# Strassen block products in the z projections of an fp32 graph-attention kernel

### What is the reference?

```python
z_l = x @ W_lang.T;  z_g = x @ W_grav.T;  v = x @ W_V.T
zn  = z_l / max(norm(z_l), 1e-8)
A_l = max(zn @ zn.T, 0) * not_eye
d2  = max(sq + sq.T - 2 * z_g @ z_g.T, 0)            # sq = sum(z_g * z_g)
A_g = exp(-d2 / (2 * sigma**2)) * not_eye
K   = w_l * rownorm(A_l * adj) + (1 - w_l) * rownorm(A_g * adj)
out = layernorm(x + (K @ v) @ W_O.T)
```

### Which lines change?

The two groups of rows and the two halves of the features form a 2x2 block matrix B; the two halves of a weight's input and output features form A. Per weight, z is then seven block products of sums in Winograd's form instead of eight. In the names of the code: P1 = A11 B11, P2 = A12 B21 (unchanged operands, `z_first`), P7 with S3 and T3, P6 with S2 and T2, P4 with A22 and T4, P5 with S1 and T1, P3 with S4 and B22. Each product is 4 units (2 weights x 2 row blocks) of 2 chunks x 3 matmuls, 24 matmuls of 512 columns, 168 in all. Each sum S and T is formed in float32 and split into hi and lo again; results are combined by additions.

The sums 128x512 (2 chunks by 256 columns for S, one chunk for T): S3 (x2) and T3 (x2) on VectorE; S1, S2, S4, T2, T4, T1 (x2 each) on GpSimd, and four more additions of 128x512 there for P5 + P7. VectorE gets 12 additions of PSUM or SBUF blocks (`u2`, `z21`, `z22`, `z12`, of 4 each). The c jobs now come directly behind P2, ahead of P7. The order of TensorE becomes:

```diff
             warm_up(3, 17)
             z_first()
-            for j in range(DC):
-                z_job(0, GRAV, j)
-            z_job(1, LANG, 0)
+            c_jobs()
+            seventh()
+            sixth()
+            fourth()
             grams(0)
-            for j in range(1, DC):
-                z_job(1, LANG, j)
-            for j in range(DC):
-                z_job(1, GRAV, j)
-            c_job(0)
+            fifth()
+            third()
             grams(1)
-            for i in range(1, DC):
-                c_job(i)
             for t in range(TILES):
                 v_job(("v", 0, t))
```

Loads are issued with fewer waits, the weights' left output halves first, and W_V and W_O (all 2 MB) go ahead of the right halves and of group 1's xT:

```diff
+            for c in range(DC):
+                if c > 0:
+                    sp.dma_start(x_stage[0][:, c, :], xT[0, c]).then_inc(x_loaded[0][c], 16)
+                    sp.dma_start(w_stage[LANG][:, c, HALVES[0]], wT_lang[c][:, HALVES[0]]).then_inc(w_loaded[LANG][c], 16)
+                sp.dma_start(w_stage[GRAV][:, c, HALVES[0]], wT_grav[c][:, HALVES[0]]).then_inc(w_loaded[GRAV][c], 16)
+            for c in range(DC):
+                sp.dma_start(w_stage[VAL][:, c, :], w_v[c]).then_inc(w_loaded[VAL][c], 16)
+                sp.dma_start(w_stage[OUT][:, c, :], wT_o[c]).then_inc(w_loaded[OUT][c], 16)
```

GpSimd's new work:

```diff
+            def s_sum(m, w):
+                staged = w_stage[w]
+                if m == 1:
...
+                    pool.tensor_tensor(staged[:, *A21], staged[:, *A21], staged[:, *A22],
+                                       ALU.add).then_inc(s_sum_ready[1], 1)
+                elif m == 2:
+                    pool.wait_ge(a22_lo_ready, w + 1)
+                    pool.wait_ge(s_sum_ready[1], w + 1)
+                    pool.tensor_tensor(staged[:, *A22], staged[:, *A22], staged[:, *A11],
+                                       ALU.subtract).then_inc(s_sum_ready[2], 1)
...
+            def t_sum(m, k):
+                out_ = t_sum_of[m][:, k, :]
+                if m == 2:
+                    pool.wait_ge(t_sum_ready[3], k + 1)
+                    pool.wait_ge(h_lo_ready[0], DC)
+                    pool.tensor_tensor(out_, t_sum_of[3][:, k, :], x_stage[0][:, k, :],
+                                       ALU.add).then_inc(t_sum_ready[2], 1)
...
+            def fifth_and_seventh(u):
+                w, jj = UNITS[u]
+                pool.wait_ge(p5_copied, u + 1)
+                pool.wait_ge(p7_copied, u + 1)
+                pool.tensor_tensor(zT[1][w][:, 2 + jj, :], zT[1][w][:, 2 + jj, :], zT[1][w][:, jj, :],
+                                   ALU.add).then_inc(p57_ready, 1)
+            for w in (LANG, GRAV):
+                s_sum(1, w)
+            for w in (LANG, GRAV):
+                s_sum(2, w)
+            for m in (2, 4, 1):
+                for k in range(2):
+                    t_sum(m, k)
+            for w in (LANG, GRAV):
+                s_sum(4, w)
...
             norms(0)
+            for u in range(len(UNITS)):
+                fifth_and_seventh(u)
             norms(1)
```

VectorE's order from the end of the W_V and W_O splits on:

```diff
+            for w in (LANG, GRAV):
+                s_sum(w)
+            for w in (LANG, GRAV):
+                s_part(3, w)
+            for w in (LANG, GRAV):
+                a22_part(w)
+            t_sum(0)
+            t_part(3, 0)
+            t_sum(1)
+            c_part(0)
+            t_part(3, 1)
+            for i in range(1, DC):
+                c_part(i)
+            for w in (LANG, GRAV):
+                s_part(2, w)
+            for k in range(2):
+                t_part(2, k)
...
             cosines(0)
+            cosines_T(0)
+            z22(0)
+            z22(1)
+            z12(0)
             distances(0)
+            z12(1)
+            z22(2)
+            z12(2)
+            z22(3)
+            z12(3)
             gravity(0)
             factors(0)
...
             squared_norms(1)
             cosines(1)
+            direct_kT(0)
+            cosines_T(1)
             distances(1)
```

and what TensorE waits for ahead of P6 and of each group's grams:

```diff
+            def sixth():
+                pe.wait_ge(t_lo_ready[2], 2)
+                for u, (w, jj) in enumerate(UNITS):
+                    pe.wait_ge(s_lo_ready[2], w + 1)
+                    pe.wait_ge(lo_written, u + 1)
+                    for k in range(2):
+                        last = three(side_banks[u], quarter(w, S_PLACE[2], k, jj), right(2, k), start=(k == 0))
+                    last.then_inc(p_filled[6], 1)
...
             def grams(g):
-                pe.wait_ge(hi_written, HI_COUNT["z", g, GRAV, DC - 1])
                 for w in (LANG, GRAV):
+                    for ready in ((z11_ready, z21_ready), (z12_ready, z22_ready))[g]:
+                        pe.wait_ge(ready, 2 * w + 2)
+                    pe.wait_ge(u2_ready, 3 + g)
```

More of the change, by code:

```diff
@@ L31, in adj_resnorm @@
     assert P == 2 * N and ROWS == D == 512 and GROUPS == 2 and DC == TILES
-    order = [("z", g, w, j) for g in range(GROUPS) for w in (LANG, GRAV) for j in range(DC)]
-    order += [("c", i) for i in range(DC)]
+    UNITS = [(w, jj) for w in (LANG, GRAV) for jj in range(2)]
+    order = [("c", i) for i in range(DC)]
     order += [("v", 0, 0), ("v", 0, 1), ("v", 0, 2), ("v", 0, 3), ("v", 1, 0),
@@ L63, in adj_resnorm @@
         gram_banks = [bank_[:, :, :, :].rearrange("p t w n -> p (t w n)") for bank_ in gram]
[L64 to L76, removed]
+        side_banks = [spare_bank[:, :], aux[:, :], gram_banks[0], gram_banks[1]]
+        ring_banks = [bank_[:, :] for bank_ in ring]
+        SUM_BANK = [side_banks[0], side_banks[1], ring_banks[0], ring_banks[1]]
+        BANK = {("c", i): side_banks[i] for i in range(DC)}
+        BANK |= {("v", 0, t): ring_banks[(t + 2) % RING] for t in range(TILES)}
+        BANK |= {("v", 1, 0): ring_banks[2], ("v", 1, 1): ring_banks[3], ("v", 1, 2): ring_banks[0],
+                 ("v", 1, 3, 0): ring_banks[3][:, 0:HALF], ("v", 1, 3, 1): ring_banks[0][:, 0:HALF],
+                 ("out", 0, 0): gram_banks[0], ("out", 0, 1): spare_bank[:, :],
+                 ("out", 0, 2): aux[:, :], ("out", 0, 3): gram_banks[1],
+                 ("out", 1, 0): ring_banks[1], ("out", 1, 1): ring_banks[2], ("out", 1, 2): gram_banks[0],
+                 ("out", 1, 3, 0): spare_bank[:, 0:HALF], ("out", 1, 3, 1): aux[:, 0:HALF]}
+        BEFORE_IN_BANK = {("v", 1, 0): ("v", 0, 0), ("v", 1, 1): ("v", 0, 1), ("v", 1, 2): ("v", 0, 2),
+                          ("v", 1, 3, 0): ("v", 1, 1), ("v", 1, 3, 1): ("v", 1, 2)}
         stage = [sb(f"stage{i}", [P, DC, D]) for i in range(4)]
-        W_SLOT, XT_SLOT, ROWS_SLOT = (0, 2, 0, 1), (1, 3), (2, 3)
+        XT_SLOT, ROWS_SLOT = (1, 3), (2, 3)
         rows = [stage[s] for s in ROWS_SLOT]
@@ L151, in adj_resnorm @@
         ring_filled = sem("ring_filled")
+        a22_hi_ready = sem("a22_hi_ready")
+        a22_lo_ready = sem("a22_lo_ready")
+        s_sum_ready = {m: sem(f"s_sum_ready{m}") for m in (1, 2, 3, 4)}
+        s_hi_ready = {m: sem(f"s_hi_ready{m}") for m in (1, 2, 3, 4)}
+        s_lo_ready = {m: sem(f"s_lo_ready{m}") for m in (1, 2, 3, 4)}
+        t_sum_ready = {m: sem(f"t_sum_ready{m}") for m in (1, 2, 3, 4)}
+        t_hi_ready = {m: sem(f"t_hi_ready{m}") for m in (1, 2, 3, 4)}
+        t_lo_ready = {m: sem(f"t_lo_ready{m}") for m in (1, 2, 3, 4)}
+        p_filled = {m: sem(f"p_filled{m}") for m in (1, 2, 3, 4, 5, 6, 7)}
+        p1_lang_copied = sem("p1_lang_copied")
+        p1_grav_copied = sem("p1_grav_copied")
+        z11_ready = sem("z11_ready")
+        z12_ready = sem("z12_ready")
+        z21_ready = sem("z21_ready")
+        z22_ready = sem("z22_ready")
+        u2_ready = sem("u2_ready")
+        p7_copied = sem("p7_copied")
+        p5_copied = sem("p5_copied")
+        p57_ready = sem("p57_ready")
         hi_written = sem("hi_written")
@@ L169, in adj_resnorm @@
         factor_loaded = sem("factor_loaded")
+        masked_T_ready = sem("masked_T_ready")
         lang_T_ready = sem("lang_T_ready")
@@ L237, in _ @@
             sp.dma_start(scal[:, 1:2], log_sigma.partition_broadcast(P)).then_inc(small_loaded, 16)
+            for m in (1, 2, 3, 4):
+                sp.wait_ge(s_lo_ready[m], 2)
+            sp.dma_start(rows[0][:, :, :], x_rows[0].rearrange("t p d -> p t d")).then_inc(rows_loaded[0], 16)
             sp.wait_ge(h_lo_ready[1], DC)
+            sp.wait_ge(t_sum_ready[1], 2)
+            sp.wait_ge(t_sum_ready[3], 2)
             sp.dma_start(rows[1][:, :, :], x_rows[1].rearrange("t p d -> p t d")).then_inc(rows_loaded[1], 16)
@@ L350, in take @@
                     return
[L351 to L364, removed]
+                pe.wait_ge(hi_written, HI_COUNT[BEFORE_IN_BANK[name]])
             def warm_up(zero, rippled):
@@ L374, in warm_up, with three @@
                     pe.matmul(gram_banks[0][:, 0:2 * P], rows_[:, 0:P], rows_, start=True, stop=True)
-            def z_products(g, w, j, c, ns=range(3)):
-                operands = ((w_hi, hT_hi), (w_hi, hT_lo), (w_lo, hT_hi))
+            def three(psum, a, b, start=False, ns=range(3)):
+                (a_hi, a_lo), (b_hi, b_lo) = a, b
```

(208 more changed lines are left out.)

250 lines of the change are left out of this document (140 added, 110 removed).

### What did one profiled run look like?

How to read it: one execution, slowest core, us unless ns; L and a number is a source line. 1 busy time by engine, 2 the same in 40 slices (tenths; PEclk the granted TensorE clock), 3 DMA queues, 4 the chain that set the end, 5 groups by cost and what they waited for, 6 DMA issues and landing times.

```text
span 101.4 us, 1985 instructions; the slowest of 8 cores (100.1 to 101.4 us)
## 1 busy us (share of the span) xinstructions
PE 95.3 (94%) x666; PEld 77.5 (76%) x666; DVE 43.5 (43%) x98; ACT 42.5 (42%) x80; POOL 14.9 (15%) x43
## 2 busy tenths in 40 slices
PE   5999999999999999999999999999999999999910
PEld 5978888888888988888888898888888855856800
DVE  1063799045544981037300168223650067506470
ACT  2542253688766202227222430222742242855750
POOL 3000002000001409100000002800000003713720
PEclk9999999999999999999999999999999999999995
DMA  0598999698946400110020000020001300234263
GB/s 4 174 254 271 332 321 300 229 290 252 350 149 244 183 0 0 40 65 6 2 85 19 0 6 0 2 80 23 0 0 29 82 0 0 98 112 157 95 240 135
DMA packets 7930, 11.74 MB, mean 116 GB/s; under 512 B 1904, under 2 KB 2672, under 8 KB 7920
## 3 DMA queue, kind: packets, MB, share of 16 engines
q1 hardware_dynamic: 7488, 11.23, 35.1%
q10 hardware_dynamic: 432, 0.39, 1.2%
HBM read 9.50 MB, written 2.11 MB: 115 GB/s over the span
## 4 chain that ended last, share of the span: by engine, by line
PE 94%; DVE 1%; POOLq 1%; issue 1%; DVEq 0%
PE ring L462 22%; PE ring L380 22%; PE ring L363 11%; PE ring L399 9%; PE gram L514 8%; PE gram L380 5%; PE gram L374 4%; PE aux L380 3%; PE spare_bank L380 3%; PE ring L428 3%; PE ring L487 1%; PE gram L487 1%; PE gram L370 1%; PE gram L475 1%; PE aux L487 1%; PE aux L502 1%
## 5 line engine op out<-in xcount | busy, mean ns | idle before, releaser
L561 ACT ACTIVATE zT<-ring 128x512 f32<-128x512 f32 x12 | 7.2, 598 | 17.7 <-PE ring L380 15.5
L462 PE MATMUL ring<-w_hi,hT_hi 128*128 128x512 f32 (+1 forms) x36 | 13.4, 372 | 0.0
L462 PE MATMUL ring<-w_lo,hT_hi 128*128 128x512 f32 (+1 forms) x36 | 13.2, 366 | 0.0
L462 PE MATMUL ring<-w_hi,hT_lo 128*128 128x512 f32 (+1 forms) x36 | 13.2, 365 | 0.0
L380 PE MATMUL ring<-hT_hi,w_hi 128*128 128x512 f32 x32 | 12.6, 392 | 0.0
L725 DVE TENSOR_TENSOR w_lo<-stage,w_hi 128x512 fp32r<-128x512 f32 x16 | 10.7, 704 | 4.3 <-ACT w_hi L553 4.3
L380 PE MATMUL ring<-hT_hi,w_lo 128*128 128x512 f32 x32 | 12.5, 389 | 0.0
L380 PE MATMUL ring<-hT_lo,w_hi 128*128 128x512 f32 x32 | 12.5, 389 | 0.0
L462 PEld LDWEIGHTS ring<-w_hi,hT_hi 128*128 128x128 f32 x36 | 6.8, 188 | 2.7 <-issue 1.6
L721 DVE TENSOR_TENSOR w_lo<-ring,w_hi 128x512 fp32r<-128x512 f32 x4 | 2.8, 692 | 14.1 <-ACT w_hi L561 14.1
L561 ACT ACTIVATE stage<-ring 128x512 f32<-128x512 f32 (+1 forms) x8 | 4.5, 568 | 8.7 <-PE ring L462 8.7
(11 more groups left out here) (132 smaller groups left out, 160.8 us busy)
## 6 DMA issues: line engine op xcount, KB each, us to landing
stage<-x SPq DMA_DIRECT2D x2, 1024.0 KB, 10.2
stage<-xT SPq DMA_DIRECT2D x7, 256.0 KB, 9.6
out<-stage SPq DMA_DIRECT2D x7, 256.0 KB, 2.3
stage<-wT_grav SPq DMA_DIRECT2D x4, 256.0 KB, 8.8
stage<-w_v SPq DMA_DIRECT2D x4, 256.0 KB, 5.4
stage<-wT_o SPq DMA_DIRECT2D x4, 256.0 KB, 7.8
stage<-wT_lang SPq DMA_DIRECT2D x3, 256.0 KB, 8.3
spread<-cols_dram SPq DMA_DIRECT2D x4, 128.0 KB, 2.8
```

The lines of the kernel that those rows point to most:

```text
L462: last = pe.matmul(bank(name), a[g][:, c, tile], b[:, c, cols_], start=(c == 0 and n == 0), stop=(c == DC - 1 and n == 2))
L561: act.activation(dst, bank(name), ACT.Copy).then_inc(hi_written, 1)
```

### What were the times without the change?

| | us |
|---|---|
| time, median of 3 runs (lowest to highest) | 103.76 (103.59 to 105.03) |
| span of the profiled execution, slowest core | 101.4 |
| the eight cores' spans | 100.1 to 101.4 |
| the profiled execution's own time | not given |
| TensorE busy | 95.3 (94%) |
| VectorE busy | 43.5 (43%) |
| ScalarE busy | 42.5 (42%) |
| GpSimd busy | 14.9 (15%) |
| DMA, mean over the span | 116 GB/s, 11.74 MB |

### Did it help?

Run time went up by 19.1%.

The changed kernel takes 122.91 us (median, 122.16 to 123.89) against 103.68 us for the kernel before in the same executions: a ratio of 1.1915, 95% interval 1.1866 to 1.1964. It is 19 us slower. The profiled execution took 123.89 us, its slowest core spans 122.4 us. Where the executions of one kernel fall into a faster and a slower set, ratios are of the faster ones, and ranges hold all.

What follows compares the result with a forecast made beforehand. TensorE was taken to bound the kernel; 103.76 - 5.5 (dropped matmuls) + 1 (start) + 2.5 (P6) + 1 (grams of group 1) + 1 (kT(1)) = 103.8 us, range 100.2 to 107.0.

Steps and rivals of the forecast that it cites:

- 24 dropped matmuls at 229 ns are worth 5.5 us: On TensorE: dropping 24 of 192 z matmuls of 229 ns saves 5.5 us if nothing new stops TensorE.
- GpSimd and VectorE take turns: Beside VectorE's subtractions: GpSimd's sums don't run in parallel; each of 512 columns costs VectorE an estimated 0.8 to 1.2 us.
- 16 VectorE operations, 10.4 us, have 11 us until TensorE wants P6: Between W_O's last split and P6: 16 operations of 0.65 us fit only beside GpSimd's sums; stall put at 2.5 us.
- 8.2 us of c jobs, P6 wanted at about 34 us: TensorE ahead of P6: P1 and P2 10.9 us from 6 us, c jobs 8.2, P7 5.5, 1 us start stall.
- GpSimd's own time for a sum: GpSimd's sums: the forecast priced only their cost to VectorE, 0.8 to 1.2 us for 512 columns.
- About 1 us of wait ahead of grams(1), for the last z12 and z22: Behind P3: group 1's grams wait about 1 us for z12 and z22, behind four GpSimd sums and distances(0).
- 1 us at kT(1), since 21.2 us of TensorE's work cover a chain of 22.3 us: At kT(1): with c jobs gone, v jobs and an output pair set cover 21.2 of 22.3 us; 1 us stall.
- No term for the clock: TensorE throughout: the sum counted dropped matmuls at 229 ns each and had no term for a slower clock.

### Why was the prediction wrong?

The prediction was 103.8 us with a range up to 107.0; the kernel took 122.91 us, 1.19 times the kernel before. **The main cause is that the sums of Strassen's form put VectorE and GpSimd on TensorE's path, where the two take turns at SBUF, and that TensorE runs at half its clock behind each of its four long waits.** With GpSimd's sums cut to 4 columns the ratio falls from 1.19 to 1.07, and with the same sums done whole by VectorE it is 1.12 in one execution and up to 1.15 in five others. Most of the rest is the order of VectorE's queue. Of the 19.1 us that the forecast was short, the profile shows 5.0 us as longer waits ahead of P7 and P6 (7.5 us where 2.5 were forecast), 1.9 us ahead of grams(1) (2.9 for 1), 3.5 us ahead of the last outputs (4.5 for 1) and 9.2 us as slow clock. Point by point:

- *24 dropped matmuls at 229 ns are worth 5.5 us.* Right: with the waits removed TensorE is busy 90.1 us instead of 95.3 us.
- *GpSimd and VectorE take turns.* Right in mechanism. The first GpSimd sum of 128x512 takes 1.29 us, and two VectorE subtractions take 2.9 to 3.4 us beside such sums and 1.28 us without. The Trainium skill, SBUF — State Buffer, section "Who interferes with whom", says the same: a VectorE instruction with two SBUF inputs contends with a GpSimd instruction that reads SBUF, one with at most one SBUF input, outside the two-port modes, doesn't. The trace agrees: the rests of c, with a PSUM source, take 1.27 us for two beside the sums.
- *16 VectorE operations, 10.4 us, have 11 us until TensorE wants P6; six GpSimd sums at 0.8 to 1.2 us each stretch them by 5 to 7 us; VectorE's idle time takes up part, and 2.5 us of stall at P6 is left.* **This step failed, in its size.** TensorE waited 3.1 us ahead of P7 and 4.4 us ahead of P6. The operations are 18, not 16. They were busy 20.5 us where they take 12.0 us with GpSimd's sums cut to 4 columns, so the sums cost VectorE 8.5 us. That is 0.7 to 0.8 us a sum, near the low end of the estimate; but GpSimd doesn't stop at the six sums that P6 needs. It goes on to T4, T1 and S4, so that some eleven fall into this stretch, and beside those extra ones the rests of S2 and T2, which P6 waits for, take 6.35 us instead of 2.57 us. These 3.8 us are most of the 4.4 us ahead of P6. Nor was there much idle time to take any of it up: VectorE waited about 1.3 us in the whole stretch. Holding T4, T1 and S4 back until P6 has its operands wasn't tried.
- *8.2 us of c jobs, P6 wanted at about 34 us.* The terms given add up to 31.6 us. All four c jobs are 48 matmuls, 10.9 us, with which the 34 us comes out, so this slip didn't move the forecast.
- *GpSimd's own time for a sum* wasn't a term of the prediction. Measured: 1.3 to 1.7 us. The Trainium skill, GPSIMD Engine Reference, section "Elementwise — side-by-side cycle accounting", gives 4497 ns for an add of 2048 elements; a quarter of that, 1.1 us, is an estimate for 512, and the trace has 1.29 us.
- *About 1 us of wait ahead of grams(1), for the last z12 and z22.* The wait is 2.9 us. Its cause was named by half: z12(1) stands in VectorE's queue behind distances(0), which waits for a DRAM round trip. With that order alone turned round the wait goes and the kernel is 4.6 us faster, though the wait ahead of group 1's outputs grows from 3.9 to 6.0 us.
- *1 us at kT(1), since 21.2 us of TensorE's work cover a chain of 22.3 us.* This step failed in its mechanism. The chain took 20.8 us and kT(1) was ready at 103.2 us, before TensorE had done its v jobs, but group 0's statistics stood behind it on VectorE, the normalisation behind those on ScalarE, and a copy of v behind that; TensorE waited 4.5 us for the copy. With the statistics put ahead of direct_kT(1), the kernel took 1.093 instead of 1.19 times the kernel before. Only with GpSimd's sums cut to 4 columns and both of VectorE's orders turned round did kT(1) itself hold TensorE, for 3.1 us.
- *No term for the clock.* **This term, put at nothing, is the largest part of the miss.** The sum took matmuls at 229 ns throughout, as the kernel before had no wait long enough to show anything else. In the kernel after, the clock of the slowest core is 0.50 from 45 to 50 us, behind the wait of 4.4 us, and the slow matmuls and grams cost 9.2 us, 1.7 times the 5.4 us that the change saves. Dummy matmuls in three waits gave back 4.1 us. The Trainium skill, TensorE: Matmul & The Clock Gate, section "What's actually happening", has a gate with two states, full and half, set by how busy the array has been; the trace of the changed kernel agrees, with matmuls 0.23 or 0.43 us apart. On the chip of four of the other runs there is also a stretch without a wait, 18.6 to 26.8 us with GpSimd's sums cut to 4 columns, where they are 0.26 us apart at a granted clock of 0.81 (20 to 25 us), which is neither of the two.

The removals don't add. Cutting the sums to 4 columns is worth 13 us, the statistics ahead of direct_kT(1) 10 us and the z12 and z22 ahead of distances(0) 4.6 us, each alone. Together they bring the ratio from 1.19 to 1.012 in one execution, 18.6 us, and to 1.03 to 1.04 in three others. Behind each wait stood the next. Even so the kernel isn't faster than before. Two things that none of these edits touched remain, and that they are the reason was only argued: the three c jobs (8.4 us) that covered the chain to kT(1) have moved ahead of grams(1), and the first products wait 1.7 us for their loads. Putting the c jobs back wasn't tried, nor were the whole sums on VectorE together with both orders turned round, so whether this form can win at all here is open.

### What carries over to other kernels?

Count what a saving on the busy engine puts on the others: every operation that will run in the stretch, not only those that the next product needs. Add VectorE's and GpSimd's times as one engine's wherever both read two operands from SBUF: here two sums on GpSimd (3.41 us) and two subtractions on VectorE (1.28 us by themselves) kept VectorE busy for 3.42 us. In each engine's queue, look for work that others need standing behind a wait for a DRAM round trip. And price every long new wait of TensorE twice: waits of 2.9 to 4.5 us brought 1.6 to 3.0 us of half clock behind them. It isn't a certain cost: with the sums cut and both orders turned round, the clock stayed full behind a wait of 3.1 us.

### What did the hardware show that wasn't expected?

- A GpSimd multiply of 128x64 takes 0.75 to 0.77 us beside VectorE subtractions with two SBUF sources and 0.32 us beside those that read a PSUM bank. With the sums on VectorE, one that began while VectorE stood idle took 0.31 us. More than half of the time of this short operation in the kernel before was thus waiting. From the kernel with GpSimd's sums on 4 columns, at a time when VectorE takes the rests of c from PSUM:

```profile
32.33 0.32 POOL L390 TENSOR_TENSOR mask<-adj_own,not_eye 128x64 f32<-128x64 f32 x1
```

- Useless matmuls in a wait made the kernel 4.1 us faster.
- A 4 KB store to DRAM took 4.0 us to land in the kernel after at 66.6 us, while 2 MB of rows of x were coming in, and 1.4 us at 86.0 us. No run here moved the loads. They can't be the only cause: with dummy matmuls in the waits such a store took 3.37 us at 77.1 us, where the DMA share was 0.03.
